# Taking turns between the gathers of expert weights and the turning of gathered x, with x six blocks ahead

## The edit

The transposes of a block's x (from block 4 on) wait until a gather of W2 has landed: that of block b - 6, or for blocks 4 and 5 that of block 1. On GpSimd the gather of W1 of block b + 2 waits until x of block b + 6 has been turned, and x is gathered six blocks ahead in place of five. At the start of the stage x of blocks 2 and 3 is gathered before the first weights, W1 of block 0 waits for x of block 1 to be turned, and W2 of block 1 for x of block 3. Sizes, buffers and arithmetic stay.

```diff
@@ turn_xg (SyncE)
                 sp.wait_ge(g_xg[b % 2], 32 * (b // 2 + 1))
                 if b >= NXT:
+                    sp.wait_ge(g_w2[b % 2], 16 * ((b - NXT) // 2 + 1))
+                elif b >= 4:
+                    sp.wait_ge(g_w2[1], 16)
+                if b >= NXT:
                     sp.wait_ge(e_up, 6 * (b - NXT + 1))
@@ pool (GpSimd)
+            def turned_x(b):
+                g.wait_ge(g_xt[b % NXT], 32 * (b // NXT + 1))
+
             def get_x(b):
                 if b >= 2:
-                    g.wait_ge(g_xt[(b - 2) % NXT], 32 * ((b - 2) // NXT + 1))
+                    turned_x(b - 2)
@@
             get_x(0)
             get_x(1)
             get_prm(0)
+            get_x(2)
+            get_x(3)
             g.wait_ge(d_ec, 16 * CASTS)
+            turned_x(1)
             get_w1(0)
             get_w2(0)
             get_w1(1)
             get_prm(1)
+            turned_x(3)
             get_w2(1)
-            for b in range(2, NXT - 1):
-                get_x(b)
+            get_x(4)
+            get_x(5)
             for b in range(NB):
                 if b >= 2:
                     add_out(b - 2, 1)
-                if b + NXT - 1 < NB:
-                    get_x(b + NXT - 1)
+                if b + NXT < NB:
+                    get_x(b + NXT)
                 if b + 2 < NB:
                     get_prm(b + 2)
+                    if b + NXT < NB:
+                        turned_x(b + NXT)
                     get_w1(b + 2)
                 if b:
                     add_out(b - 1, 0)
```

## What the kernel has to compute

```python
xn = _layernorm(x, axis=-1)
x = x + attn_ref(xn, ...) + ffn_ref(xn, ...)

def ffn_ref(h):                     # dense, 1024 -> 4096 -> 1024
    return relu(h @ W1 + b1) @ W2 + b2

def attn_ref(xf):                   # 6 experts, 1024 -> 1536 -> 1024, the best 2 of each token
    h = gelu(layernorm(xf @ r1_w + r1_b) * ln_g + ln_b)
    p = softmax((h @ r2_w + r2_b) / temp + route_bias)
    top_v, top_i = top_k(p, 2)
    probs = zeros_like(p).at[rows, top_i].set(top_v)
    hh = einsum('nd,edf->enf', xf, W1) + b1
    act = where(even expert, gelu(hh), silu(hh))
    return einsum('ne,end->nd', probs, einsum('enf,efd->end', act, W2) + b2)
```

## Where the time went without the edit

| what | value |
|---|---|
| time, median of 3 runs | 1861.08 us (1853.78 to 2008.83) |
| time of the profiled execution | 1841.33 us |
| its span, slowest core / all cores | 1839.1 us / 1794.9 to 1839.1 us |
| PE busy | 1746.3 us (95%) |
| up of an expert block, L478 | 96 matmuls, 10.48 us |
| down of an expert block, L495 | 48 matmuls, 10.36 us |
| DMA queue 0 (software), 1000 to 1839 us | 59.4% of 16 engines |
| DMA queue 1 (hardware, the transposes in it) | 25.2% of 16 engines |

### Profiler output for the unedited kernel

The page is one execution under the profiler, slowest core; times in us unless marked ns, Lnnn a source line. Parts: engine busy times, 40 slices in busy tenths (PEclk is TensorE's granted clock), DMA queues, the critical chain, the costliest instruction groups (busy, mean ns, idle before and its releaser), DMA issues.

```text
span 1839.1 us, 27743 instructions; the slowest of 8 cores (1794.9 to 1839.1 us)
## 1 busy us (share of the span) xinstructions
PE 1746.3 (95%) x10042; PEld 968.8 (53%) x10042; DVE 592.7 (32%) x1389; ACT 722.7 (39%) x1271; POOL 443.7 (24%) x450
## 2 busy tenths in 40 slices
PE   4899999999999999999999999998979999999996
PEld 2344444443444444444444666665656666666663
DVE  4145343243423433434311232232222233222332
ACT  2321411312213122132130566664646665656652
POOL 2001112011011111110120254423324443335321
PEclk9999999999999999999999999999989999999998
DMA  9994486787595777865818897698979988999763
GB/s 212 195 172 84 86 126 134 115 118 124 99 145 127 96 134 127 142 122 92 160 39 274 203 146 137 140 158 169 202 131 148 143 151 208 249 131 161 146 168 64
DMA packets 174309, 265.71 MB, mean 144 GB/s; under 512 B 121520, under 2 KB 121904, under 8 KB 170448
## 3 DMA queue, kind: packets, MB, share of 16 engines
q0 software_dynamic: 52112, 180.33, 52.0%
q1 hardware_dynamic: 121488, 82.60, 25.7%
q10 hardware_dynamic: 576, 1.02, 0.2%
HBM read 418.47 MB, written 102.24 MB: 283 GB/s over the span
## 4 chain that ended last, share of the span: by engine, by line
PE 72%; DMA 18%; issue 4%; DVE 2%; POOL 1%; another core or an unknown queue 1%; ACT 1%; DVEq 0%; POOLq 0%; ACTq 0%; SPq 0%
PE ps L386 23%; PE ps L392 18%; PE ps L478 15%; PE ps L495 14%; DMA y<-big,reps 5%; DMA y<-xin,reps 3%; DMA big<-ws,reps 3%; DMA big<-fW 3%; PE ps L313 2%; DMA y<-yb 2%; DMA yb<-x 2%; POOL r1buf L1170 0%; POOL big L1137 0%; DMA y<-yb,reps 0%
## 5 line engine op out<-in xcount | busy, mean ns | idle before, releaser
L386 PE MATMUL ps<-big 128*128 128x512 bf16 x2024 | 448.2, 384 | 20.2 <-DMA big<-fW 6.7
L392 PE MATMUL ps<-big 128*128 128x512 bf16 x2048 | 447.9, 379 | 1.1 <-ACT big L565 1.1
L495 PE MATMUL ps<-big 128*128 128x512 bf16 x1776 | 392.6, 381 | 20.8 <-DMA big<-ws,reps 19.6
L478 PE MATMUL ps<-big 128*128 128x256 bf16 x3552 | 396.4, 274 | 5.9 <-ACT big L589 4.2
L478 PEld LDWEIGHTS ps<-big 128*128 128x128 bf16 x3552 | 348.6, 98 | 55.7 <-issue 6.9
L589 ACT ACTIVATE big<-ps,bb,big 128x256 bf16<-128x256 f32 x576 | 280.5, 574 | 200.7 <-PE ps L478 186.8
L386 PEld LDWEIGHTS ps<-big 128*128 128x128 bf16 x2024 | 199.2, 99 | 264.8 <-issue 34.4
L565 ACT ACTIVATE big<-ps,csts 128x512 bf16<-128x512 f32 x256 | 174.8, 687 | 398.8 <-PE ps L386 376.3
L392 PEld LDWEIGHTS ps<-big 128*128 128x128 bf16 x2048 | 198.5, 98 | 236.4 <-issue 2.0
L495 PEld LDWEIGHTS ps<-big 128*128 128x128 bf16 x1776 | 174.2, 98 | 226.0 <-issue 26.5
L589 ACT ACTIVATE big<-ps,bb,reps 128x256 bf16<-128x256 f32 x312 | 151.1, 575 | 108.3 <-PE ps L478 107.2
(11 more groups left out here) (129 smaller groups left out, 699.9 us busy)
## 6 DMA issues: line engine op xcount, KB each, us to landing
ws<-eW POOLq DMA_DIRECT2D x96, 384.0 KB, 9.8
yb<-x SPq DMA_DIRECT2D x34, 512.0 KB, 10.1
y<-yb SPq DMA_DIRECT2D x32, 512.0 KB, 5.7
big<-fW POOLq DMA_DIRECT2D x14, 1024.0 KB, 79.0
xin<-x SPq DMA_DIRECT2D x26, 512.0 KB, 13.1
xs<-xn SPq DMA_DIRECT2D x12, 256.0 KB
xs<-hgG SPq DMA_DIRECT2D x12, 256.0 KB
big<-fW POOLq DMA_DIRECT2D x4, 512.0 KB, 44.7
```

Of the source, the lines that this page charges most:

```text
L386: mm = t.matmul(UPB[n % 3][:, :], big[:, O_W1 + f * 1024 + k * 128:O_W1 + f * 1024 + (k + 1) * 128], big[:, xo + k * 512:xo + (k + 1) * 51 ...
L392: return t.matmul(dn_bank(hn)[:, :], big[:, O_H + f * 512 + i * 128:O_H + f * 512 + (i + 1) * 128], big[:, O_W2 + f * 1024 + h * 512:O_W2 ...
L478: mm = t.matmul(EB[q][:, j * 256:(j + 1) * 256], big[:, w + f * 1024 + k * 128:w + f * 1024 + (k + 1) * 128], big[:, x0 + k * 256:x0 + (k ...
L495: mm = t.matmul(ED[h][:, :], big[:, h0 + f * 256 + i * 128:h0 + f * 256 + (i + 1) * 128], big[:, w + f * 1024 + h * 512:w + f * 1024 + (h ...
```

## Timing with the edit

Slower: a run takes 6.7% more time than it did.

The changed kernel takes 1987.45 us (median of 4 runs), the kernel before 1857.58: the ratio is 1.067, with a 95% interval of 1.058 to 1.077. The ratio leaves out the slowest run of each kernel, 2008.83 us before and the profiled 2001.04 us after, the latter with the cores of the first die at a lower clock than those of the second.

What follows compares the result with a forecast made beforehand. TensorE was taken to set the pace at 20.84 us a block; the undisturbed 1795 us, plus 5 to 10 at the start, plus about 10 for remaining collisions and timed runs above the profiled one, gave 1815 us, between 1797 and 1885.

Steps and rivals of the forecast that it cites:

- Transposes and gathers of weights starve one another, and keeping them apart ends it: Expert stage: transposes and weight gathers in flight together slow each other, six transposes taking 55.57 us; the change removes that collision.
- That would give up to 44 us on the worst core: Core 0 against core 4: 19.6 us of waits for weights, the other half of 44 us from the clock dropping afterwards.
- The wait costs 6.6 us, of which 1.3 is hidden, and mostly fits in GpSimd's slack of 4.3 us: GpSimd's list, every block: a 6.6 us wait, 1.3 hidden by issuing parameters, against an estimated 4.3 us of existing waits.
- Mostly fit: GpSimd's list: the 5.3 us left of the added wait mostly go into slack of 4.3 us in each of 35 blocks.
- The rival, a chain that does not fit in 20.84 us: Gather x, turn x, gather weights exceeds TensorE's block: 80 us over 1815, about 1905 with clock; slower by over 2%: 0.20.
- A clock that falls after a wait: TensorE's clock drops after each wait for weights; part of the 44 us between cores and of the rival's about 1905.
- 5 to 10 us at the start: Start of the expert stage: W1 of block 2 now waits for x of block 6, costing some 5 to 10 us.

## Looking back

### Why the prediction was wrong

The forecast was a faster kernel, 1815 us in 1797 to 1885; measured were 1987 us against 1858, a ratio of 1.067 (1.058 to 1.077). Main cause: in every pass of its loop GpSimd, whose list is in order, now waits until the x that it has just asked for has been gathered and turned, before it issues the next W1. Its pass went from PE's 20.84 us to 25.2 us on average (core 4, blocks 4 to 31), and PE, once its lead was used up, followed. With that one wait taken out of the changed kernel it took 1869.0 us where the kernel before took 1873.3, and the expert stage, 903.9 to 914.7 us long on the eight cores with the change, took 784.8 to 820.0 (before the change: 778.5 to 807.2). With that one wait put into the kernel before it took 1969.8 us, ratio 1.058 (1.040 to 1.075).

Point by point:

- **Transposes and gathers of weights starve one another, and keeping them apart ends it.** Right. Core 4's longest transpose fell from 23.2 to 1.7 us, and on all cores the longest time that a gather of weights was under way from 46.6 to 12.6 us. The DMA engines went from mostly 8 or 9 tenths busy to mostly 5 to 7, with the same bytes over a longer stage. One reading behind this step was wrong: the six transposes that were said to take 55.57 us have 22 us of records, the longest 12.99, and idle time between them.
- **That would give up to 44 us on the worst core.** Too much, and not seen. The 44.2 us between the spans of core 0 and core 4 before were put down to 19.6 us of waits and to the clock after them. But the first up of the two cores starts at different times (timeline, core 0, then core 4, before):

```profile
1019.28 10.80 PE L478 MATMUL ps<-big 128*128 128x256 bf16 x96
...
1000.60 10.64 PE L478 MATMUL ps<-big 128*128 128x256 bf16 x96
```

  So 18.7 us of the difference lie before the expert stage, which the change does not touch, and 26.2 in it (804.7 against 778.5 us), of which the waits take 19.6 and at most some 7 are left for the clock. The stage begins between 999.5 and 1027.7 us on the eight cores, not at 1019 on each. The kernel that kept SyncE's wait for W2 but not GpSimd's had its slow transposes back and the time of the kernel before, and so had the one in which GpSimd waited for the turn of one block earlier (784.0 to 810.9 us of expert stage); so no run had both PE at its pace and the collision gone. On core 4 of the kernel before transposes took up to 23.2 us, but its gathers of weights were under way for 12.3 us at most, and from 1060 us on PE never waited for weights: there the collision cost PE nothing.
- **The wait costs 6.6 us, of which 1.3 is hidden, and mostly fits in GpSimd's slack of 4.3 us.** This is the step that failed, by the size of the term. The 6.6 us ran from the issue of the second gather of x to the end of the last transpose in the records. The wait ends only when the transpose has landed. Measured from 1109.66 to 1120.77 us on core 4 it is 11.1 us: 5.9 until the transposes start (4.2 was taken), 2.6 for both, and 2.6 more until GpSimd goes on (none was taken). GpSimd idles 8.8 us there, not 5.3. The Trainium skill, page DMA: Bandwidth & Descriptors, section Anatomy of one DMA — SWDGE (gpsimd) path, puts a fixed cost of about 2.0 us on each DMA, most of it the receipt that the last byte has landed. The trace agrees for an empty gather of weights (2.1 us to landing); a gather of 128 rows of x took 5.5 us in this stretch, right behind an add of 512 KB, and 3.3 to 3.8 us at 952 to 971 us, where the page's fit, 2.0 us plus bytes over 436 GB/s, would make it an estimated 2.6.
- **"Mostly fit".** Even by the prediction's own numbers 5.3 is more than 4.3, which over 35 blocks is 35 us that its sum left out, and a loop that is longer than the bottleneck's period has no "mostly": the excess is paid in every block once the lead is gone. In a quiet pass of core 4 the rest of the list takes 14.3 us, which leaves 6.5 for the wait; 8.8 - 6.5 is the 2.3 us by which the lead shrinks.
- **The rival, a chain that does not fit in 20.84 us, priced at 80 us and "about 1905".** The right mechanism, with too little of it. Of the 27 passes from W1 of block 4 to that of block 31 on core 4, the 20 quiet ones took 23.7 us on average, 2.8 over PE's 20.84, and the seven with or right behind a gather that really moves weights lost 5 to 13. W1 of block 10 took 11.4 us to land and the add issued behind it 12.6, and the add's landing holds up the next pass. On average it is 25.2 - 20.84 = 4.4 us a pass, about 118 us over the 27.
- **A clock that falls after a wait.** Right. Of the 141.5 us between core 4's spans 15.2 lie before the expert stage (its first up starts at 1015.8 us, not at 1000.6) and 125.5 in it, the rest behind it. In the stage PE waited some 97 us more for weights (98.3 against 1.6), and the mean matmul of an up went from 273 to 282 ns, 9 x 3552 = 32 us; the two together are a little more than the 125.5. That splits the time and does not say that a steady clock would have saved 32 us: where PE follows GpSimd, a faster PE would wait longer. No run tested that. The row-by-row view of core 4 after, around the wait of 8.58 us before 1062.46 us (columns: stretch, length, busy time of PE, PE load, DVE, ACT, POOL, then granted clock, DMA share, GB/s):

```profile
1052.00:1054.00 2.00, 1.88 (x9) 0.68 (x7) 0.22 (x1) 0.00 (x0) 0.64 (x1) 1.00 0.95 248
1056.00:1058.00 2.00, 0.00 (x0) 0.00 (x0) 0.78 (x3) 0.00 (x0) 0.00 (x0) 0.58 1.20 192
1058.00:1060.00 2.00, 0.00 (x0) 0.00 (x0) 2.00 (x4) 0.00 (x0) 0.00 (x1) 0.50 0.30 63
...
1064.00:1066.00 2.00, 2.00 (x11) 1.38 (x10) 0.00 (x0) 0.00 (x0) 0.85 (x1) 0.50 0.74 172
1068.00:1070.00 2.00, 2.00 (x20) 1.80 (x19) 0.00 (x0) 1.02 (x2) 0.00 (x0) 1.00 0.71 143
```

  The granted clock goes from 1.00 to 0.50 (2.4 to 1.2 GHz) while PE idles and is still at 0.50 in the first matmuls after it: 11 of them in 2 us, against 20 later.
- **5 to 10 us at the start, as W1 of block 2 waits for x of block 6.** About right: that wait of 8.58 us is W1 of block 2, which the kernel before had for a wait of 1.6.

A fact that the forecast did not use: most gathers of weights move nothing here, so weights were late less because of bandwidth than because their issue was late. It was the order of GpSimd's list, not the load on the DMA engines, that had to be counted.

### What to carry to other kernels

Before a wait is put into an in-order list that feeds the bottleneck, add up one whole pass of that list, each round trip from issue to landing (not to the last record of the transfer), and compare it with the bottleneck's period: below it the wait is free, above it the excess is paid in every pass. If order must be enforced, wait for something that was issued a pass earlier; the same wait on the turn of one block earlier left GpSimd at 20.84 us in a quiet pass, and the expert stage as long as before the change (784.0 to 810.9 us against 778.5 to 807.2), though it did not keep the two kinds of transfer apart. DMA engines that get less busy are no sign of a gain when the stage is bound by when transfers are issued.

### What the runs showed of the hardware

- A transpose of 128 x 1024 bf16 from SBUF to SBUF takes 1.2 to 1.3 us in the records when nothing else is heavy, with 3.2 us from issue to landing, and up to 23.5 us in the records beside gathers of weights of 3.15 MB each (core 0 before, from 1559 us). On core 7 of the kernel before two of them took 38.7 us to land on the median.
- A gather of 3.15 MB of weights was under way for 7.7 to 13.0 us in the four kernels in which GpSimd waits for the turn just asked for, and for up to 46.6 us in the three others. In that slow stretch the DMA engines were 0.99 busy and moved 105 GB/s (core 7 before, 1216 to 1262 us).
- An indirect gather whose 128 rows are all out of bounds still takes GpSimd 1.0 us to issue and 2.1 us to land, and its semaphore holds up whoever waits for it, as PE did in 20 of 37 blocks on core 4 after: W1 came 2.4 to 3.0 us before its up.
- An add of 512 KB to DRAM landed in 6.6 us on the median, and in 12.6 us when it was issued behind a gather that moved weights (11.4 us).
